# First two conditioning sections straight into columns, and the first modulation and key-weight split shared by two engines, in an adaLN transformer block

## The diff under test

The two sections are computed with 128 by 128 blocks of the weight stationary and the 4 columns of `cT` moving, so that they come out as columns. The first three of the four blocks of the contraction are summed in one part of the bank, the last stands in another, and DVE adds the two into `modc`. `mr`, its copies by ACT and the products against `sel` go away. All transpositions of `h` now stand behind both sections, each tile in a bank of its own, and those of the key weight behind them. ACT modulates and rounds tiles 0 and 2 of `h`, DVE tiles 1 and 3 (and takes the low part of tile 1), POOL the other low parts. ACT takes the high part of the key weight, DVE the low one.

```diff
-        k_bank = [bank[6], bank[7], bank[4], bank[5]]
+        h0_bank = [bank[2], bank[3], bank[4], bank[6]]
+        k_bank = [bank[7], bank[5], bank[2], bank[3]]
+        mod_bank = [bank[0], bank[5]]
...
+        h0_tile = [lin[:, 0, :], neg[:, 0, :], lin[:, 1, :], neg[:, 1, :]]
...
@@ sync @@
-            sp.wait_ge(tr_full, tr_at[("h", 0, KT - 1)] + 1)
+            sp.wait_ge(h0_tr, KT)
             load_xa(1)
...
@@ tensor @@
+            def mod_direct(i, o):
+
+                for n, ks in enumerate((range(KT - 1), range(KT - 1, KT))):
+                    for k in ks:
+                        pe.wait_ge(ld_wm[i][k], 16)
+                    for m in range(KT):
+                        at = (n * KT + m) * NB
+                        for k in ks:
+                            mm = nc.tensor.matmul(o[:, at:at + NB], wm[i][:, k, m * P:(m + 1) * P], cT[:, k, 0:NB],
+                                                  start=k == ks[0], stop=k == ks[-1])
+                mm.then_inc(wm_used, 1)
...
             for i in range(2):
-                mod_rows(wm[i], pj[i], ld_wm[i]).then_inc(wm_used, 1)
-            transposes("h", 0, xa, range(2))
-            pe.wait_ge(sel_ready, 1)
-            for i in range(2):
-                pe.wait_ge(mod_row, i + 1)
-                mm = mod_columns(mr[:, i, :], bank[5], i * KT * NB)
-            mm.then_inc(wm_used, 1)
-            transposes("h", 0, xa, range(2, 3))
-            key_weight(0)
-            transposes("h", 0, xa, range(3, 4))
-            for kt in range(1, KT):
+                mod_direct(i, mod_bank[i])
+            pe.wait_ge(xhat_ready, TT)
+            for kt in range(KT):
+                for t in range(TT):
+                    mm = nc.tensor.transpose(h0_bank[kt][:, t * P:(t + 1) * P], xa[:, t, kt * P:(kt + 1) * P], ident[:, :])
+                mm.then_inc(h0_tr, 1)
+            for kt in range(KT):
                 key_weight(kt)
...
@@ scalar @@
-            for i in range(2):
-                act.wait_ge(wm_used, i + 1)
-                nc.scalar.activation(mr[:, i, :], pj[i][:, :], ACT.Copy).then_inc(mod_row, 1)
...
             act.wait_ge(mod_ready, 2)
-            modulate("h", 0)
+            for n, kt in enumerate((0, 2)):
+                act.wait_ge(h0_tr, kt + 1)
+                nc.scalar.activation(h0_tile[kt], h0_bank[kt][:, :], ACT.Identity,
+                                     bias=modc[:, 0, kt, 0:1], scale=modc[:, 1, kt, 0:1]).then_inc(h0_val, 1)
+                act.wait_ge(h0_val, n + 1)
+                nc.scalar.activation(h_hi[:, kt, :], h0_tile[kt], ACT.Copy).then_inc(h0_hi, 1)
+            for kt in range(KT):
+                act.wait_ge(k_tr, kt + 1)
+                nc.scalar.activation(w_hi[KW][:, kt, :], k_bank[kt][:, :], ACT.Copy).then_inc(w_hi_done, 1)
...
@@ vector @@
             def key_weight(kt):
 
-                ps = k_bank[kt][:, :]
-                dve.wait_ge(k_tr, kt + 1)
-                nc.vector.tensor_copy(w_hi[KW][:, kt, :], ps).then_inc(w_hi_done, 1)
                 dve.wait_ge(w_hi_done, kt + 1)
-                nc.vector.tensor_tensor(w_lo[KW][:, kt, :], ps, w_hi[KW][:, kt, :].bitcast(F32), ALU.subtract).then_inc(w_ready, 1)
+                nc.vector.tensor_tensor(w_lo[KW][:, kt, :], k_bank[kt][:, :], w_hi[KW][:, kt, :].bitcast(F32), ALU.subtract).then_inc(w_ready, 1)
...
+            def first_modulation(i, plus):
+                parts = mod_bank[i][:, 0:2 * KT * NB].rearrange("p (n k b) -> p n k b", n=2, b=NB)
+                dve.wait_ge(wm_used, i + 1)
+                nc.vector.tensor_scalar(modc[:, i, :, :], parts[:, 0], plus, None, ALU.add).then_inc(mod_part, 1)
+                dve.wait_ge(mod_part, i + 1)
+                nc.vector.tensor_tensor(modc[:, i, :, :], parts[:, 1], modc[:, i, :, :], ALU.add).then_inc(mod_ready, 1)
...
-            modulation(0, bank[5][:, :], 0.0)
-            modulation(1, bank[5][:, KT * NB:], 1.0)
+            first_modulation(0, 0.0)
...
+            first_modulation(1, 1.0)
+            dve.wait_ge(mod_ready, 2)
+            for n, kt in enumerate((1, 3)):
+                dve.wait_ge(h0_tr, kt + 1)
+                nc.vector.tensor_scalar(h0_tile[kt], h0_bank[kt][:, :], modc[:, 1, kt, 0:1], modc[:, 0, kt, 0:1],
+                                        ALU.mult, ALU.add).then_inc(h0_val_dve, 1)
+                dve.wait_ge(h0_val_dve, n + 1)
+                nc.vector.tensor_copy(h_hi[:, kt, :], h0_tile[kt]).then_inc(h0_hi_dve, 1)
+                if kt == 1:
+                    dve.wait_ge(h0_hi_dve, 1)
+                    nc.vector.tensor_tensor(h_lo[:, kt, :], h0_tile[kt], h_hi[:, kt, :].bitcast(F32), ALU.subtract).then_inc(h0_lo_dve, 1)
...
@@ gpsimd @@
-            for kt in range(KT):
-                to_lo(("h", 0, kt))
-            pool.wait_ge(wm_used, 3)
+            for n, kt in enumerate((0, 2, 3)):
+                if kt == 3:
+                    pool.wait_ge(h0_hi_dve, 2)
+                else:
+                    pool.wait_ge(h0_hi, n + 1)
+                nc.gpsimd.tensor_tensor(h_lo[:, kt, :], h0_tile[kt], h_hi[:, kt, :].bitcast(F32), ALU.subtract).then_inc(h0_lo, 1)
+            pool.wait_ge(wm_used, 2)
```

More of the change, by code:

```diff
@@ L131, in build @@
         gr = put("gr", [NB, 2, D], F32, r_ot)
-        mr = put("mr", [P, 2, D], F32, r_ot)
         r_ga = region(2 * TILE)
@@ L224, in build @@
         g_ps, col_ps, sel_ready, cT_zero = sem("g_ps"), sem("col_ps"), sem("sel_ready"), sem("cT_zero")
+        h0_tr, h0_val, h0_hi, h0_lo = sem("h0_tr"), sem("h0_val"), sem("h0_hi"), sem("h0_lo")
+        h0_val_dve, h0_hi_dve, h0_lo_dve = sem("h0_val_dve"), sem("h0_hi_dve"), sem("h0_lo_dve")
+        mod_part = sem("mod_part")
         k_tr, ld_k = sem("k_tr"), [sem(f"ld_k{k}") for k in range(KT)]
@@ L275, in use_chunk @@
                     use(tr_at, ("chunk", n, i))
-        for kt in range(KT):
-            use(tr_at, ("h", 0, kt))
-            use_split(("h", 0, kt), act_at)
         for b in range(NB):
@@ L550, in wait_pj @@
                 if n < 2:
-                    pe.wait_ge(mod_ready, 2)
                     return
@@ L595, in project_tile @@
                         pe.wait_ge(w_ready, KT * w + kt + 1)
-                    if t == 0 and kind in ("k", "o"):
+                    if t == 0 and b == 0 and kind == "k":
+                        if kt == 1:
+                            pe.wait_ge(h0_lo_dve, 1)
+                        else:
+                            pe.wait_ge(h0_lo, max(kt, 1))
+                    elif t == 0 and kind in ("k", "o"):
                         pe.wait_ge(split_lo, split_at[("h" if kind == "k" else "a", b, kt)] + 1)
@@ L667, in hadamard2, with mod_rows @@
                     nc.tensor.matmul(banks[i][:, :], had2_r[:, :], f2z_lo[:, i, :], start=False, stop=True).then_inc(full, 1)
-            def mod_rows(w, o, loads=None):
+            def mod_rows(w, o):
                 for k in range(KT):
-                    if loads:
-                        pe.wait_ge(loads[k], 16)
                     mm = nc.tensor.matmul(o[Q32 * k:Q32 * k + Q32, :], cT[:, k, :], w[:, k, :], start=True, stop=True)
                 return mm
+            def mod_direct(i, o):
[8 more added lines that the diff above has]
+                mm.then_inc(wm_used, 1)
             def mod_columns(rows, o, at):
@@ L688, in key_weight @@
                 pe.wait_ge(ld_k[kt], 16)
-                if kt == 3:
+                if kt == 1:
                     pe.wait_ge(mod_ready, 2)
+                elif kt == 2:
+                    pe.wait_ge(h0_val, 1)
+                elif kt == 3:
+                    pe.wait_ge(h0_val_dve, 1)
                 for o in range(KT):
@@ L730, in _ @@
                         for i in range(2):
-                            pe.wait_ge(mod_row, 5 + i)
+                            pe.wait_ge(mod_row, 3 + i)
                             mm = mod_columns(mrx[:, i, :], ab, i * KT * NB)
@@ L745, in _ @@
                     if b == 0 and t == 3:
-                        pe.wait_ge(mod_row, 3)
+                        pe.wait_ge(mod_row, 1)
+                        pe.wait_ge(sel_ready, 1)
                         mod_sum(mrx[:, 0, :], kv_bank[0]).then_inc(g_ps, 1)
@@ L770, in _ @@
                     if b == 0 and t == 1:
-                        pe.wait_ge(mod_row, 4)
+                        pe.wait_ge(mod_row, 2)
                         mod_sum(mrx[:, 1, :], kv_bank[0]).then_inc(g_ps, 1)
@@ L934, in _ @@
             nc.scalar.activation(cT[:, :, 0:NB], bank[4][:, 0:KT * NB].rearrange("p (k b) -> p k b", b=NB), ACT.Silu).then_inc(cT_ready, 1)
-            act.wait_ge(cT_ready, 1)
-            for i in range(2):
-                act.wait_ge(wm_used, i + 1)
-                nc.scalar.activation(mr[:, i, :], pj[i][:, :], ACT.Copy).then_inc(mod_row, 1)
             def mod_to_rows(ps, i):
@@ L1266, in _ @@
                 normalise(0, t, xa, xa)
-            dve.wait_ge(wm_used, 3)
-            modulation(0, bank[5][:, :], 0.0)
```

(9 more changed lines are left out.)

## The computation

```python
x = L0_attn_hidden_states                      # (4, 512, 512)
mod = (_silu(L0_c) @ L0_wmod).reshape(4, 6, 1, 512)
sa, ca, ga, sb, cb, gb = (mod[:, i] for i in range(6))
ga = (2 * (ga >= 0) - 1) * jnp.maximum(jnp.abs(ga), 0.25)   # gb the same
h = _layernorm(x, axis=-1) * (1 + ca) + sa
x = x + ga * attention(h)          # linear attention, 16 heads, elu + 1 features, k_w, v_w, q_w, o_w
h = _layernorm(x, axis=-1) * (1 + cb) + sb
x = x + gb * ffn(h)                # silu(h W1^T) * (h W3^T), Walsh-Hadamard over 2048, W2
```

## The kernel as it stood

| what | value |
|---|---|
| time, median of 3 runs | 870.37 us (869.21 to 871.89) |
| the profiled execution's own time | 871.75 us |
| its span on the core | 870.0 us |
| PE busy | 812.1 us (93%) |
| PEld busy | 647.8 us (74%) |
| DVE busy | 420.6 us (48%) |
| ACT busy | 283.6 us (33%) |
| POOL busy | 372.2 us (43%) |
| chain that ended last, by engine | PE 76%, POOL 6%, DVE 5%, ACT 4%, issue 3%, DMA 3%, SPq 1% |

### Profiler output for the unedited kernel

How to read it: one execution, slowest core, us unless ns; L and a number is a source line. 1 busy time by engine, 2 the same in 40 slices (tenths; PEclk the granted TensorE clock), 3 DMA queues, 4 the chain that set the end, 5 groups by cost and what they waited for, 6 DMA issues and landing times.

```text
span 870.0 us, 10704 instructions
## 1 busy us (share of the span) xinstructions
PE 812.1 (93%) x3609; PEld 647.8 (74%) x3609; DVE 420.6 (48%) x651; ACT 283.6 (33%) x453; POOL 372.2 (43%) x289
## 2 busy tenths in 40 slices
PE   6896669989989879989999999999999999999997
PEld 3673458768768668778888888888888888888885
DVE  3867338458457666534334434434443433442333
ACT  3646346466466424432122112121212211212111
POOL 4346132842843855654523522532542442352232
PEclk9899879999999899999999999999999999999999
DMA  8853422342265215321200200200200200000112
GB/s 235 185 125 122 114 64 66 126 120 58 85 167 148 96 54 144 94 49 19 32 25 11 38 24 10 40 0 26 45 2 24 42 6 24 0 0 0 49 49 97
DMA packets 134907, 56.86 MB, mean 65 GB/s; under 512 B 113484, under 2 KB 115536, under 8 KB 134872
## 3 DMA queue, kind: packets, MB, share of 16 engines
q1 hardware_dynamic: 134872, 56.42, 24.8%
HBM read 43.79 MB, written 12.60 MB: 65 GB/s over the span
## 4 chain that ended last, share of the span: by engine, by line
PE 76%; POOL 6%; DVE 5%; ACT 4%; issue 3%; DMA 3%; SPq 1%; POOLq 0%; DVEq 0%; ACTq 0%
PE bank L543 23%; PE bank L545 23%; PE bank L544 23%; DMA w_hadamard_scratch<-c_tr 2%; POOL h_lo L1476 2%; POOL xt L1493 1%; POOL xt L371 1%; PE bank L646 1%; PE bank L674 1%; PE bank L583 1%; ACT val L851 1%; DMA wm<-in_L_wmod_dram 1%; SPq L402 1%; POOL f_lo L1460 1%; DVE val L1147 1%
## 5 line engine op out<-in xcount | busy, mean ns | idle before, releaser
L378 POOL TENSOR_TENSOR x1res<-x1res,ot 128x512 f32<-128x512 f32 x126 | 163.2, 1295 | 204.3 <-DVE ot L1387 193.8
L543 PE MATMUL bank<-h_hi,f_hi 128*128 128x512 f32 x512 | 201.5, 393 | 5.0 <-DVEq L1375 2.8
L545 PE MATMUL bank<-h_hi,f_lo 128*128 128x512 f32 x512 | 200.9, 392 | 0.0
L544 PE MATMUL bank<-h_lo,f_hi 128*128 128x512 f32 x512 | 200.7, 392 | 0.0
L1387 DVE TENSOR_TENSOR ot<-bank,gb_bc 128x512 f32<-128x512 f32 x128 | 87.9, 691 | 97.2 <-POOL x1res L378 59.9
L1401 DVE TENSOR_TENSOR hid<-bank,gate 128x512 f32<-128x512 f32 x64 | 44.2, 691 | 168.8 <-PE bank L545 163.0
L543 PEld LDWEIGHTS bank<-h_hi,f_hi 128*128 128x128 f32 x512 | 96.1, 188 | 27.9 <-DVEq L1375 3.3
L1028 ACT ACTIVATE gate<-bank 128x512 f32<-128x512 f32 x64 | 38.3, 598 | 231.6 <-PE bank L545 231.6
L545 PEld LDWEIGHTS bank<-h_hi,f_lo 128*128 128x128 f32 x512 | 96.1, 188 | 21.7
L544 PEld LDWEIGHTS bank<-h_lo,f_hi 128*128 128x128 f32 x512 | 96.2, 188 | 21.4
L543 PE MATMUL bank<-f_hi,hd_hi 128*128 128x512 f32 x256 | 100.1, 391 | 1.1 <-DVE hd_lo L1403 1.1
(11 more groups left out here) (166 smaller groups left out, 1187.4 us busy)
## 6 DMA issues: line engine op xcount, KB each, us to landing
fraw<-in_L_ffn_W_dram SPq DMA_DIRECT2D x256, 32.0 KB, 1.9
wmx<-in_L_wmod_dram SPq DMA_DIRECT2D x4, 1024.0 KB, 5.2
c_raw<-in_L_ffn_W_dram SPq DMA_DIRECT2D x32, 128.0 KB, 2.9
xt<-_attn_hidden_states_dram SPq DMA_DIRECT2D x16, 256.0 KB, 2.7
w_hadamard_scratch<-c_tr SPq DMA_DIRECT2D x8, 512.0 KB, 4.1
x_scratch<-xt SPq DMA_DIRECT2D x16, 256.0 KB, 2.0
f2raw<-w_hadamard_scratch SPq DMA_DIRECT2D x8, 512.0 KB, 3.6
x1res<-x_scratch SPq DMA_DIRECT2D x4, 1024.0 KB, 6.7
```

Source lines behind the costliest of these rows:

```text
L378: eng.tensor_tensor(xr, xr, ot[:, t % 2, :], ALU.add).then_inc(added, 1)
L543: nc.tensor.matmul(o, l_hi, r_hi, start=first, stop=False)
L544: nc.tensor.matmul(o, l_hi, r_lo, start=False, stop=False)
L545: return nc.tensor.matmul(o, l_lo, r_hi, start=False, stop=last)
```

## Expected

Compute chain bounds the first 28 us: products end at 16.4, transpositions at 19.8 and 23.2, plus 0.63, 0.69, about 0.2: 24.7 us. That is 3.2 before 27.88; less 0.3 for the clock, 2.9 gained: 867.5 us, range 864.9 to 870.6.

## Measured

The edit hardly moved the run time (+0.31%).

| | before | changed |
|---|---|---|
| median of 20 runs | 870.58 us (868.56 to 873.4) | 873.12 us (871.32 to 875.05) |
| ratio to before, 95% interval | | 1.0031 (1.0021 to 1.0040) |
| span of the profiled execution | 870.0 us | 872.8 us |

The change makes the kernel 2.5 us slower, where 2.9 us of gain were forecast. The measured median lies 2.5 us above the upper end of the range.

The account below looks back on a forecast made before the run.

Parts of the forecast that it names:

- sixteen small products of the second section: Start of the kernel, on PE: from the third load at 12.98 us, 3.4 us of products, ending at 16.4 us.
- the fourth low part of the key weight: Last wait of the key projection, finished by DVE: forecast at 24.7 us, 3.2 us before 27.88.
- 32 transpositions: PE after the sections: sixteen of h, 0.21 us each, end at 19.8 us, sixteen of the key weight at 23.2.
- its strongest risk: Under the key projection: clock falls, matmuls take twice as long, 4 to 8 us lost, 873.5 us; chance of slower 0.11.
- Transpositions of h: On PE behind the second section: sixteen at 0.21 us each, from 1.66 us for eight, ending at 19.8 us.
- ACT and DVE keep up while PE transposes: Before the key projection: each handles two tiles of h meanwhile; after PE's last transposition only 0.63, 0.69 and about 0.2 us.

## Looking back

### Why the prediction was wrong

**The main cause: the small products run at half of PE's clock, and it does not rise under them.** Computed straight into columns, the two sections are 32 products with a 128 by 128 weight stationary and 4 columns moving. They kept PE busy without a gap from 6.62 to 20.4 us, 64 rows 0.213 us apart. The same shape stood 0.106 us apart in the kernel before, where products of 512 moving columns had gone ahead. With the sections put back into rows of 512 columns (and with them the two copies by ACT and the turning into columns), while ACT and DVE kept sharing the modulation and the key weight, the kernel took 867.5 us: 5.6 us less than the changed one, and 3.2 us less than before. With dense products put in front, the very same small products stood 0.11 us apart for 2.5 us, until the granted clock fell from 1.00 to 0.50 in the middle of them; then 0.213 again. At the low clock a section as rows of 512 columns is the cheaper one: it occupied PE for 4.6 and 4.3 us in the kernel before, waits for loads included, and 6.8 us as columns. The Trainium skill, "TensorE: Matmul & The Clock Gate", section "Part 1: The HAM clock gate (the "warmup" mystery)", says that the throttled clock is the default and that activity releases it. The traces agree on the default. They add that these small products kept PE busy without a gap for 13.8 us and did not release it.

**The term that was mis-sized.** The prediction priced sixteen small products of the second section at 3.4 us, from eight that had taken 1.70 us, and let them begin when the third load of that section lands, at 12.98 us: end at 16.4 us. The price came from rows at the full clock and was used where nothing had raised the clock. In the trace each section takes 32 rows at 0.213, 6.8 us, so the first one alone occupies PE until 13.4 us, past that landing, and the second ends at 20.4 us, 4.0 us late. Had the rows stood at 0.11 us, the first section would have been done at about 10.1 us (an estimate from these rows), and the second would have waited for its loads, as forecast.

The forecast put the fourth low part of the key weight at 24.7 us; it came at 29.07 us, 4.4 us late. The products make 4.0 of this. Two further errors nearly cancelled: PE needed 4.9 us for its 32 transpositions and not 6.8, and the fourth low part followed 3.7 us behind the last of them and not 1.5.

**The warning was there, and read the wrong way round.** The prediction named a falling clock as its strongest risk, but placed it under the key projection, with 4 to 8 us. There the granted clock read 1.00 (24 to 30 us). What struck was that the clock had not risen at all while the small products ran, for 13.8 us. So the 873.5 us that the prediction gave for its risk lie close to the measured 873.12 us by luck. That the granted clock averaged 0.67 between 19.2 and 24.4 us in the kernel before, behind its 16 rows of small products and a pause of PE of 1.2 us, was in the profile. And the profile's clock column printed 1.00 ahead of that, although the products of 512 columns took 1.06 us a row there and 0.59 us a row from 46 us on: the comparison of equal rows shows the low clock, the column does not.

**Transpositions of h.** 0.21 us each was measured at the low clock, since the eight in the kernel before ran mostly before the clock rose. In the changed kernel they took 0.21 too, and those of the key weight, at the full clock, 0.11. So the prediction used a low-clock price for the transpositions and a full-clock price for the products. The first error (3.4 us for the key weight, where 1.9 were measured) made its sum too long, the second too short.

**What stood last.** The prediction let ACT and DVE keep up while PE transposes, so that everything waits for PE's last transposition. This step failed too. Measured, it is DVE: from its first tile to the fourth low part it works almost without a gap, 6.75 us in the changed kernel, 5.81 with the sections as rows. In a second trace of the changed kernel PE's transpositions of the key weight took 3.00 us instead of 1.91, and DVE's 6.75 us stayed the same. Nor does the key projection wait for the fourth low part any more: it begins behind the first one (27.29 us), and the fourth is done 0.5 us before PE comes to it. The difference between 6.75 and 5.81 us is one rounding that took 1.37 us beside an operation of POOL and 0.43 us without. Against the kernel with the sections as rows, a start 3.90 us later and a chain 0.94 us longer make the 4.84 us by which the fourth low part came later (29.07 against 24.23 us).

**The rest of the change.** With the sections left as rows, everything else of the change brought 3.2 us (ratio 0.9959, 0.9942 to 0.9976): the shared modulation and key weight, and the new order and banks of PE's transpositions. That this kernel took 867.5 us, the very time forecast for the whole change, is chance. How much of the gain is the sharing stays open. In the kernel before, PE paused for 1.2 us at 19 us and then transposed at a granted clock of 0.50 (20.4 to 23.7 us); with the new order it did not pause there, and the clock was full (16.0 to 22.4 us). The sections as columns alone, without the rest, cost 3.7 us (874.46 against 870.74, ratio 1.0039).

**Where the 2.5 us are.** In the first pair of traces the stage at the start ends only 1.5 us later than before (30.49 against 29.02 us), and the whole is 2.8 us longer. In a second pair the stage ends 3.6 us later (31.17 against 27.54). In the kernel before, PE's clock rises under the rows of 512 columns or just behind them, at a time that differs from execution to execution, so its stage ends early or late; that of the changed one is late in both. The means are 2.55 us apart, of the size of the measured 2.54, but two traces each cannot show more than that: the four executions themselves lie 4.1 us apart in the mean. Two idle copies that moved the kernel before by 1.2 us at this place cost 1.65 us (0.2 to 2.4), so what is lost at the start does come through to the end, within that wide interval. How much of single differences comes from falls of the clock later on stays open; so does why the sections alone cost 1.3 us more than the sections with the sharing, when their stage ends at about the same time (the intervals of the two ratios overlap).

### What to carry to other kernels

A price taken from a row holds at the clock that the row had: before it is used, ask what kept PE dense ahead of it, and whether that still stands after the change. Fewer columns in motion were no saving here while PE was at its low clock, and the clock did not rise while they ran; rows of 512 columns with a small conversion behind them were faster than columns computed at once. Where the clock column says nothing yet, compare the spacing of equal instructions at two places. And take the parts of a change one by one: here the sections as columns lost more than the 3.2 us that the rest had gained.

### What the runs showed of the hardware

- PE busy back to back with 128 by 128 weights and 4 moving columns did not raise its clock in 13.8 us (three traces). With dense products in front the raised clock fell while they ran: 0.11 us a row until 11.7 us, 0.213 behind.
- It did rise while PE only transposed. In the changed kernel only transpositions of 128 columns ran from 20.4 us on, and their spacing went from 0.21 to 0.11 us at about 23.2 us. In its second trace they ran from 21.1 us on and still stood 0.21 us apart until 26 us. The Trainium skill, "TensorE: Matmul & The Clock Gate", section "Part 4: PE-mode transpose", says that the full clock does not engage for transpose mode. The kernel's `nc.tensor.transpose` appears in the trace as MATMUL, which does not show whether it ran in that mode; if it did, the measurement says otherwise.
- A rounding of 128 by 512 from SBUF to SBUF on DVE took 0.43 us before POOL began and 1.37 us when POOL had begun a subtraction 0.2 us before it (1.37 in both traces of the changed kernel). The Trainium skill, "SBUF — State Buffer", section "SBUF: two separate sides", describes the port pair of DVE and GpSimd as "an **exclusive lock**, not a bandwidth split"; the trace agrees: the rounding ended at 24.54 us, 0.28 us after POOL's operation did, and the next one, 0.65 us long, ended at 26.68 us, 0.29 us after POOL's next.
- The time at which the clock rises at the start moved between executions of one program, and the end of the stage with it: `modc` stood at 19.26, 18.08 and 17.62 us in three traces that are the same program up to there.
